# An audio block on one core: carried states and inside keys widened by ScalarE, with a new order of all queues

## The diff under test

Three things. The carried states are widened by ScalarE, one copy per head into the diagonal blocks of `ab`, whose other entries are zeroed once; GpSimd had multiplied all of `af` with a mask of heads. The inside keys `ki` are made by ScalarE: one instruction per distance n between query and key (0 to 7), scaled by one column `pw[:, n]`, which writes a diagonal of the eight level rows; VectorE had made one instruction per query position j, with a row of powers. The number of instructions and of elements is the same. And the lists of SyncE, GpSimd, ScalarE, VectorE and TensorE are in a new order, with new bank turns; some stages move by a round.

```diff
-    [("qT0", 2), ("v1", 2), ("g1", 2), ("w1_12", 3), ("w2_1", 3), ("f1_00", 3), ("nmT1", 3), ("at1", 3), ("f1_13", 3), ("q1", 1)],
+    [("w2_0", 3), ("g1", 2), ("u", 2), ("f1_02", 3), ("nT1", 1), ("at1", 3), ("f1_12", 3), ("q1", 1), ("wo1", 2)],
...
-        ki, ko, kw = sb("ki", EIGHT, 2 * GRP), sb("ko", NE - 1, 2 * GRP), sb("kw", 2 * GRP)
+        lag, ko, kw = sb("ki", EIGHT * 2 * GRP + EIGHT), sb("ko", NE - 1, 2 * GRP), sb("kw", 2 * GRP)
+        ki = lag[:, 0:EIGHT * 2 * GRP].rearrange("p (j n) -> p j n", j=EIGHT)
...
         # GpSimd
-            def states(b):
-                gp.wait_ge(af_ok, nth(b, 1, 1))
-                before(gp, s_out, b, TILES, TILES)
-                wide = [P, NST, HEADS, HD]
-                gp.tensor_tensor(ab[:, :, :].rearrange("p c (h e) -> p c h e", h=HEADS),
-                                 af[:, :].rearrange("p (o e c) -> p c o e", o=1, e=HD).to_broadcast(wide),
-                                 heads1[:, :].rearrange("p (o h e) -> p o h e", o=1, h=HEADS).to_broadcast(wide), ALU.mult).then_inc(ab_ok, 1)
...
         # ScalarE
+            def states(b):
+                act.wait_ge(af_ok, nth(b, 1, 1))
+                before(act, s_out, b, TILES, TILES)
+                if first(b):
+                    act.wait_ge(s_lev, 1)
+                for hd in range(HEADS):
+                    r = slice(HD * hd, HD * hd + HD)
+                    last = nc.scalar.activation(ab[r, :, r], af[r, :].rearrange("p (e c) -> p c e", e=HD), ACT.Copy)
+                last.then_inc(ab_ok, 1)
+
+            def inside(b, g):
+
+                act.wait_ge(ek, nth(b, 2, g + 1))
+                last_pairs(act, b, g)
+                if first(b) and g == 0:
+                    act.wait_ge(s_lev, 1)
+                    act.wait_ge(s_pw, 2)
+                w, row = min(HALF, WINS * WIN - HALF * g), 2 * GRP
+                for n in range(EIGHT):
+                    m = EIGHT - n
+                    dst = lag[:, row * n:row * n + (row + 1) * m].rearrange("p (i r) -> p i r", r=row + 1)[:, :, 0:w]
+                    dst = dst.rearrange("p i (x e) -> p i x e", e=EIGHT)[:, :, :, 0].rearrange("p i x -> p x i")
+                    src = k[:, HALF * g:HALF * g + w].rearrange("p (x e) -> p x e", e=EIGHT)[:, :, 0:m]
+                    last = nc.scalar.activation(dst, src, ACT.Identity, scale=pw[:, n:n + 1])
+                last.then_inc(kin_ok, 1)
...
         # VectorE
-            def inside(b, g):
-                if first(b) and g == 0:
-                    dve.wait_ge(s_lev, 1)
-                klevels(b, g, [(ki[:, j, :], EIGHT, j + 1, j) for j in range(EIGHT)], kin_ok)
...
         # ScalarE's list, the end of the new one
                 if (b := at(1)) is not None:
+                    exps(b, 1, 0); exps(b, 0, 0)
+                if (b := at(2)) is not None:
+                    gelu1(b, 0, 0); gelu1(b, 0, 1); gelu1(b, 0, 2); gelu1(b, 0, 3)
+                if (b := at(1)) is not None:
+                    exps(b, 1, 1); inside(b, 0); exps(b, 0, 1); tanhs(b, 0); vcopy(b, 0)
                 if (b := at(2)) is not None:
                     normed2(b, 1)
                 if (b := at(1)) is not None:
-                    vcopy(b, 1)
+                    vcopy(b, 1); exp_tokens(b)
...
```

More of the change, by code:

```diff
@@ L395, in body @@
                 if (b := at(2)) is not None:
[L396 to L404, removed]
+                    hand_gate(b); spread(b, 3)
                 if (b := at(3)) is not None:
@@ L407, in body @@
                 if (b := at(1)) is not None:
-                    spread(b, 0); hand_v(b)
+                    spread(b, 0)
+                if (b := at(0)) is not None:
+                    samples(b)
+                if (b := at(1)) is not None:
+                    hand_h1(b); hand_v(b)
                 if (b := at(3)) is not None:
                     store(b, 1)
+                if (b := at(1)) is not None:
+                    spread(b, 1); rz_out(b)
+                if (b := at(2)) is not None:
+                    expert(b)
+                if (b := at(1)) is not None:
+                    rz_back(b); spread(b, 2); hand_h2(b)
             every_round(body)
@@ L432, in pow1 @@
                 if first(b):
-                    gp.memset(ki[:, :, :], 0.0).then_inc(s_lev, 1)
+                    gp.memset(ab[:, :, :], 0.0)
+                    gp.memset(lag[:, :], 0.0).then_inc(s_lev, 1)
             def powq(b, i):
@@ L462, in body @@
             def body(at):
-                if (b := at(1)) is not None:
-                    powq(b, 1)
                 if (b := at(2)) is not None:
@@ L467, in body @@
                 if (b := at(1)) is not None:
-                    powq(b, 0)
+                    powq(b, 1); powq(b, 0)
                 if (b := at(2)) is not None:
                     resid(b, 0); pow2(b, 1); pow3(b, 0); resid(b, 1)
-                if (b := at(1)) is not None:
-                    states(b)
+                if (b := at(0)) is not None:
+                    pow1(b)
                 if (b := at(2)) is not None:
                     pow3(b, 1)
-                if (b := at(0)) is not None:
-                    pow1(b)
             every_round(body)
@@ L618, in body @@
             def body(at):
+                if (b := at(3)) is not None:
+                    xas(b, 0)
                 if (b := at(2)) is not None:
-                    gelu1(b, 0, 2); gelu1(b, 0, 3)
-                if (b := at(1)) is not None:
-                    exps(b, 0, 0); exps(b, 1, 0); vcopy(b, 0); exps(b, 0, 1)
+                    pxs(b, 2)
+                if (b := at(3)) is not None:
+                    gelu2(b, 0, 0); n2s(b, 1); gelu2(b, 0, 1); gelu2(b, 0, 2); gelu2(b, 0, 3)
+                if (b := at(2)) is not None:
+                    inside(b, 1); pxs(b, 3)
+                if (b := at(1)) is not None:
+                    hlT(b, 0); hlT(b, 1)
+                if (b := at(3)) is not None:
+                    xas(b, 1); nms(b, 1); fin(b, 0)
+                if (b := at(2)) is not None:
+                    attn_in(b); pxs(b, 4)
+                if (b := at(3)) is not None:
+                    gelu2(b, 1, 0); gelu2(b, 1, 1); gelu2(b, 1, 2)
+                if (b := at(2)) is not None:
+                    pxs(b, 5)
+                if (b := at(3)) is not None:
+                    gelu2(b, 1, 3)
+                if (b := at(1)) is not None:
+                    squares(b, 1, 0); squares(b, 1, 1); squares(b, 0, 0); squares(b, 0, 1)
+                if (b := at(2)) is not None:
+                    normed2(b, 0)
+                if (b := at(3)) is not None:
+                    fin(b, 1)
+                if (b := at(2)) is not None:
+                    pxs(b, 6); pxs(b, 7); c1s(b, 0)
+                if (b := at(1)) is not None:
+                    exps(b, 1, 0); exps(b, 0, 0)
+                if (b := at(2)) is not None:
+                    gelu1(b, 0, 0); gelu1(b, 0, 1); gelu1(b, 0, 2); gelu1(b, 0, 3)
+                if (b := at(1)) is not None:
+                    exps(b, 1, 1); inside(b, 0); exps(b, 0, 1); tanhs(b, 0); vcopy(b, 0)
                 if (b := at(2)) is not None:
@@ L635, in body @@
                 if (b := at(1)) is not None:
-                    pxs(b, 0)
+                    pxs(b, 0); tanhs(b, 1); pxs(b, 1)
                 if (b := at(2)) is not None:
-                    nms(b, 0)
+                    gelu1(b, 1, 0); gelu1(b, 1, 1); gelu1(b, 1, 2); gelu1(b, 1, 3)
                 if (b := at(0)) is not None:
@@ L641, in body @@
                 if (b := at(2)) is not None:
-                    xas(b, 0)
+                    n2s(b, 0)
                 if (b := at(1)) is not None:
-                    pxs(b, 1); pxs(b, 2)
+                    states(b)
                 if (b := at(2)) is not None:
[L646 to L671, removed]
+                    nms(b, 0)
             every_round(body)
@@ L899, in body @@
             def body(at):
+                if (b := at(3)) is not None:
+                    gated(b, 1)
                 if (b := at(2)) is not None:
-                    inside(b, 0)
+                    tokens(b, 0, 1); qlev(b, 0); mixes(b, 3)
+                if (b := at(3)) is not None:
+                    attended(b, 1); stats2(b, 1)
+                if (b := at(2)) is not None:
+                    mixes(b, 2); between(b, 0)
+                if (b := at(3)) is not None:
+                    offset2(b, 1)
+                if (b := at(2)) is not None:
+                    zscan(b)
                 if (b := at(3)) is not None:
@@ L904, in body @@
                 if (b := at(2)) is not None:
-                    between(b, 0)
+                    zmul(b)
                 if (b := at(3)) is not None:
@@ L908, in body @@
                 if (b := at(2)) is not None:
[L909 to L913, removed]
+                    decayed(b); qlev(b, 1); denominators(b)
                 if (b := at(1)) is not None:
@@ L916, in body @@
```

(119 more changed lines are left out.)

## The program it belongs to

```python
h = frames(x) @ dct.T                              # [16, 938, 128]
h = h + attention_block(layernorm(h))              # below
h = h + expert_block(layernorm(h))                 # expert = sample % 8

def attention_block(x):                            # 4 heads of 32 channels
    h = ln(x); xx = shift_by_one_frame(h)
    xq, xk, xv, xg = (h * tm + xx * (1 - tm) for tm in (tm_q, tm_k, tm_v, tm_g))
    q, k = exp(rmsnorm(xq @ Wq.T)), exp(rmsnorm(xk @ Wk.T))
    v, g = xv @ Wv.T, sigmoid(xg @ Wg.T)
    # for every frame t: A = lam * A + k_t v_t^T, z = lam * z + k_t
    #                    S_t = q_t^T A,           Z_t = q_t . z
    x = x + g * (S / Z) @ Wo.T
    return x + gelu(ln(x) @ W1.T) @ W2.T

def expert_block(x):
    x = ln(x) @ attn_w.T + attn_b + x
    y = gelu(x @ fc1[e].T + fc1_b[e]) @ fc2[e].T + fc2_b[e]
    return gelu(y @ next_w.T + next_b)
```

## Baseline

| | before |
|---|---|
| measured times | 1169.6, 1149.69, 1168.7 us |
| profiled execution | 1150.52 us, span 1148.7 us, mean granted TensorE clock 0.966 |
| TensorE products | 1012.2 us busy, 88% |
| VectorE | 922.8 us busy, 80% |
| ScalarE | 662.5 us busy, 58% |
| GpSimd | 368.8 us busy, 32%; the state widening is 16 x 5876 ns of it |
| chain that ended last | TensorE 62%, issue 17%, VectorE 15%, GpSimd 4%, ScalarE 1% |

### One profiled run, no edit

The page is one execution under the profiler, slowest core; times in us unless marked ns, Lnnn a source line. Parts: engine busy times, 40 slices in busy tenths (PEclk is TensorE's granted clock), DMA queues, the critical chain, the costliest instruction groups (busy, mean ns, idle before and its releaser), DMA issues.

```text
span 1148.7 us, 48873 instructions
## 1 busy us (share of the span) xinstructions
PE 1012.2 (88%) x20963; PEld 769.8 (67%) x20963; DVE 922.8 (80%) x2690; ACT 662.5 (58%) x1240; POOL 368.8 (32%) x175
## 2 busy tenths in 40 slices
PE   6669898998989989899999989988897979989887
PEld 6557576776667657586776767667675766757664
DVE  6889788896887968789898888878798876888742
ACT  3237574755746557475656757555575736757454
POOL 4323134241332513225142322414233251322311
PEclk9789999999999999999999999999999989999999
DMA  5423323142330413204142331414233141321320
GB/s 175 149 65 101 89 53 105 42 131 67 90 99 18 136 56 107 81 22 138 50 125 74 107 90 36 123 41 125 74 106 82 27 125 58 107 74 38 105 67 18
DMA packets 71638, 97.06 MB, mean 84 GB/s; under 512 B 11360, under 2 KB 46720, under 8 KB 71424
## 3 DMA queue, kind: packets, MB, share of 16 engines
q1 hardware_dynamic: 71424, 93.94, 28.4%
HBM read 27.89 MB, written 10.83 MB: 34 GB/s over the span
## 4 chain that ended last, share of the span: by engine, by line
PE 62%; issue 17%; DVE 15%; POOL 4%; DMA 1%; ACT 1%; SPq 0%; DVEq 0%; POOLq 0%
PE bank L1025 10%; PE bank L1191 9%; PE bank L1197 8%; PE bank L1030 6%; PE bank L1162 5%; PE bank L1169 5%; PE bank L1107 5%; DVE qq L776 3%; POOL rr L459 2%; PE bank L1102 2%; PE bank L1139 2%; PE bank L1146 2%; DVE st L702 2%; PE bank L1185 2%; POOL rr L450 1%
## 5 line engine op out<-in xcount | busy, mean ns | idle before, releaser
L1107 PE MATMUL bank<-qx,ki 128*32 128x16 f32 x7680 | 132.9, 193 | 30.2 <-issue 30.2
L438 POOL TENSOR_TENSOR nrm<-ssq,phalf 128x8 f32<-128x8 f32 x32 | 52.4, 1637 | 300.4 <-DVE ssq L752 300.3
L610 ACT ACTIVATE hid<-bank,f1b 128x512 f32<-128x512 f32 (+1 forms) x128 | 81.5, 648 | 102.3 <-PE bank L1191 97.8
L1107 PEld LDWEIGHTS bank<-qx,ki 128*32 128x32 f32 x7680 | 116.1, 112 | 32.4 <-issue 32.3
L459 POOL TENSOR_TENSOR rr<-vv,nhalf 128x8 f32<-128x8 f32 x32 | 78.5, 2452 | 158.2 <-DVE vv L715 158.2
L1169 PE MATMUL bank<-w,hid 128*128 128x128 f32 x1024 | 125.2, 281 | 2.7 <-ACT hid L590 1.5
L1191 PE MATMUL bank<-xa,f1w 128*128 128x512 f32 (+1 forms) x256 | 122.6, 616 | 4.0 <-issue 4.0
L565 ACT ACTIVATE px<-bank 128x256 f32<-128x256 f32 (+1 forms) x128 | 48.2, 377 | 132.8 <-PE bank L1146 104.4
L1169 PEld LDWEIGHTS bank<-w,hid 128*128 128x128 f32 x1024 | 120.3, 196 | 5.2 <-ACT hid L590 2.9
L444 POOL TENSOR_TENSOR ab<-af,heads 128x1792 f32<-128x1792 f32 x16 | 94.0, 5876 | 67.7 <-DVE af L815 67.7
L1162 PE MATMUL bank<-c,w 128*128 128x512 f32 (+1 forms) x256 | 113.9, 568 | 0.9 <-ACT c L584 0.9
(11 more groups left out here) (143 smaller groups left out, 2434.7 us busy)
## 6 DMA issues: line engine op xcount, KB each, us to landing
qx<-qq SPq DMA_DIRECT2D x256, 80.0 KB, 2.1
hs<-hs SPq DMA_DIRECT2D x32, 532.0 KB, 4.2
zq<-rz_dram SPq DMA_DIRECT2D x64, 128.0 KB, 4.7
gz<-gate_f SPq DMA_DIRECT2D x16, 512.0 KB
xT<-in_xT SPq DMA_DIRECT2D x16, 468.5 KB, 3.0
v_a<-v_f SPq DMA_DIRECT2D x16, 256.0 KB
v_b<-v_f SPq DMA_DIRECT2D x16, 256.0 KB
f1w<-in_fc1T SPq DMA_DIRECT2D x16, 256.0 KB
```

Of the source, the lines that this page charges most:

```text
L1107: return mm(D[r, :, t + j:t + WIN:EIGHT], ki[:, j, s0:s0 + WIN], x[:, :, t0 + j:t0 + WIN:EIGHT], start=True, stop=True)
```

## A guess before measuring

TensorE was taken to bound the kernel, busy 1012 of 1149 us, so only idle time could shrink. Closing about half of 98 us of middle gaps gave 1168.7 - 50, about 1117 us, range 1080 to 1165.

## Measured

The edit saved 5.2% of the run time.

The changed kernel takes 1095.3 us in the median (4 executions, 1095.1 to 1097.8); the kernel before, in the same comparison, 1165.3 us (1149.7 to 1169.6). The ratio is 0.9482, 95% interval 0.9394 to 0.957: faster by 5.2%. The forecast was 1117 us with a range of 1080 to 1165. Medians and ranges here are of all executions of a kernel, ratios and their intervals of those in the fast state alone.

What follows compares the result with a forecast made beforehand.

Steps and rivals of the forecast that it cites:

- half of TensorE's idle time in the middle: TensorE's middle 1000 us: about half of 98 us of idle gaps was expected to close, some 50 us.
- The step that failed: TensorE's middle gaps: most were said to end at a late VectorE result in an in-order queue.
- Relief of VectorE: VectorE loses the inside keys and its query widening shrinks: busy time from 923 to about 770 us.
- The inside keys were put at 110 us: Inside keys on VectorE: about 6.9 us per sample, 110 us in all, to be taken off it.
- The part that came from a collision with GpSimd: VectorE's query widening, 2090 ns beside GpSimd's 5.9 us state product: moving that product gives back about 45 us.
- ScalarE at about 850 us: ScalarE takes inside keys and states, 190 us in all: busy time from 662 to about 850 us.
- the forecast's line: ScalarE's instruction cost by size: 128 elements cost 491 ns, 896 cost 951; used to price both moved jobs.
- The states were put at 2.7 us per sample: Carried states on ScalarE: four instructions of 448 elements, 2.7 us per sample.
- The feared other side: ScalarE's eight-copy batches delay score copies and GELUs: 2 us net loss per sample, about 1200 us; slower by over 2%: 0.12.
- The ends: TensorE's first 60 and last 59 us: 31 us of idle time there, expected to stay.

## Looking back

### Why the time came out inside the range, and which steps were wrong

**The direction and the size held; the reason given for them did not, so the size was in part luck.** The forecast was 1117 us by closing half of TensorE's idle time in the middle. From 100 to 1000 us that idle time went from 88.0 to 35.9 us, 59% of it, and the kernel took 1095.3 us, ratio 0.9482.

**The step that failed** was that most gaps in the middle end at a late VectorE result, so that relief of VectorE would close them. Of 128 us (ahead of the first product and behind the last not counted) in which TensorE's products stood idle before, 84 end at an instruction that waits for no semaphore, nearly all in or behind long runs of short products (16 to 128 columns, one matrix instruction in 6.8 ns). There TensorE ran out of instructions: they arrive in packets of 16 KB, some 251 matrix instructions each, no two packets landed less than 3.3 us apart, and every such gap of over 250 ns ended 1.20 to 1.60 us after one, while of the 35 gaps of that length at a wait 2 did. The old order put up to five stages of short products in a row; the new one puts dense products of other samples, of 0.3 to 0.6 us each, between them, and these gaps fell to 19 us while waits for results stayed at 50 us (45 before).

**The main cause of the gain is the new order, chiefly the parting of these runs.** With both jobs put back on their old engines and only the new order kept, the kernel took 1101.2 us, ratio 0.9475, interval 0.9433 to 0.9517: the whole gain but for some 6 us. With the runs alone bunched again in the new TensorE list it took 1194.1 us, 99 us more than the changed kernel, and the gaps without a wait (supply gaps) rose from 19 to 85 us. The rival, that results merely come earlier, is not it: in the new order with the old engines the time spent at waits is higher than before (71 against 45 us in the profiled executions).

**But the parting works only with lists and bank turns fitted to it.** Parting the runs in the old kernel's TensorE list alone gave 1167.6 us, ratio 1.0036. Supply gaps fell by 30 us, but an expert product was now issued ahead of VectorE's result (42.7 us of waiting) and TensorE's busy time rose by 27 us, of which a lower clock (0.958 in the mean, 0.966 before) accounts for some 10 at most; the rest stays open. How the rest of the new order's gain divides among the other engines' lists and the bank turns was not tried.

**Relief of VectorE, 923 to 770 us: right as a number (769.2), in part by luck, and wrong as a cause.** The inside keys were put at 110 us, which is the sum of their durations; as neighbours overlap, they filled 93.3 us of busy time. Two small operations behind GpSimd's powers more than made up for it: 32 of 128x8 elements fell from 606 to 161 ns in the mean and 32 of 128x4 from 661 to 179. They fell as far with the new order alone (162 and 184), so that part is the order's. The part that came from a collision with GpSimd was read rightly: GpSimd's state product beside the query widening stretched it to 2090 ns in the mean, and without it it takes 722. Yet with the states alone moved to ScalarE in the old order VectorE lost 41.6 us and the kernel stayed at 1166.4 us, ratio 1.0013. In the new order, where few supply gaps are left (11 to 21 us), the same move is worth 13 to 19 us: 1108.6 us with the states on GpSimd and 1095.3 without when ScalarE makes the inside keys, 1101.2 and 1082.4 when VectorE does. The collision had moved there to the normalizing of the second block, four instructions of 340 ns that lasted 5.71 us beside GpSimd's 5.00 us product, and TensorE waited for it 13 times, 9.5 us in all. The Trainium skill, in "SBUF — State Buffer", section "SBUF: two separate sides", says that VectorE and GpSimd share a port pair as an exclusive lock held for a whole instruction; the 5.71 us agree.

**ScalarE at about 850 us: right as a number (846.9), by errors that cancel.** Inside keys were put at 9.2 us per sample and filled 147.1 / 16 = 9.2 of busy time. But the forecast's line gives 0.72 us for an instruction of 512 elements, and it took 1235 ns; the durations sum to 256 x 0.774 / 16 = 12.4 us per sample, and only the overlap of neighbours brings them to 9.2. The states were put at 2.7 us per sample and cost 4 x 0.984 = 3.9: one head's 448 elements on 32 partitions took 984 ns. Together the two jobs filled 210 us, not 190, and ScalarE rose by 184 alone, since the busy time of its other work came out 26 us less.

**The feared other side was real but small.** The forecast named the batches of eight key copies in front of ScalarE's other work as the way to a slower kernel, at 2 us per sample. Putting the inside keys back on VectorE in the new order gave 1082.4 us, ratio 0.9308, which is 13 us or 0.8 us per sample faster than the changed kernel. So of the two moves the states' gives 13 to 19 us and the inside keys' takes 7 to 13, and together they make the changed kernel some 6 us faster than its order alone.

**The ends.** The forecast left them as they were; the first 60 us hold 37.8 us of products, 39.4 before. For the start that held.

### What to carry to other kernels

Where TensorE runs short products, look at the idle time that the profile calls issue, and whether the instruction behind it carries a wait: if not, and an instruction packet landed just before, the remedy to try is long products between the short runs, with the other engines' lists fitted to it: parting the runs in TensorE's list alone gained nothing here, and neither did relief of VectorE by 42 us. Before crediting a change of engines inside a larger change, run the order alone. A stretched VectorE operation beside a GpSimd product is real, but its removal pays only once TensorE in fact waits for VectorE: nothing in the old order here, 13 to 19 us in the new. And price a batch of equal instructions by the busy time that it fills as well as by the mean duration of one: for the inside keys the two were 147 and 198 us on ScalarE.

### What the runs showed of the hardware that was not expected

- TensorE can starve for instructions. A run of 414 matrix instructions in 2.8 us was followed by a gap of 1.47 us inside one stage; over the kernel such gaps came to 84 us of 1149, and all 56 above 250 ns ended 1.20 to 1.60 us after a 16 KB instruction packet had landed. The Trainium skill, in "Runtime: NRT & Kernel Launch", section "Instruction fetch mechanics", says that each engine's instructions are refilled in 16 KiB blocks of 256; the 16,384-byte packets of the queue taken to be TensorE's agree, those of the other instruction queue are smaller (0.39 MB in 47, 8.3 KB in the mean). It also calls the cost of a block boundary mostly hidden, and here the measurement differs and decides: hidden among long products, but 84 us among short ones.
- More gaps came with a lower clock. With the runs bunched, products took 23 us more in all at a mean granted clock of 0.946 against 0.985; a clock below 1 in the mean is a share of time at the lower level of 1.2 GHz in place of 2.4. Whether supply gaps lower it more than other idle time was not told apart: with the runs parted in the old list, 30 us fewer supply gaps and 20 us more waits went with 0.958 against 0.966.
- ScalarE took 1235 ns to write 512 elements with a scale from memory to memory, each 513 elements behind the last in groups of eight, where its exponential of 512 elements from a bank took 597. What part the pattern of the write has was not tried.
